# A fused attention, Mamba and routed-MLP kernel: a hint on the image loop's closing branch, one instruction for the summed counts, and new slots for the side work

### Which function is being tuned?

```python
x = softmax((Wq x + bq)^T (Wk x + bk) / sqrt(C)) applied to (Wv x + bv), + x     # attention over 1024 tokens
m = mamba(ln(t), forward) + mamba(ln(t) reversed, backward)                      # t: the tokens of x
t = t + m + mlp(ln(m))                                                           # leaky relu
w = ln(t) @ wr + br                       # one weight for each token
kept = the 1023 tokens of largest w       # ties go to the lower index
t = t + ln(t) + (w * (gelu(ln(t) @ w1 + b1) @ w2 + b2) for the kept tokens, else 0)
```

### What does the change do?

Three things change. The loop gets `hint_back_edge=True`: the first instruction of each iteration on each engine then names the place of the loop's closing branch and its target. The three counts are added by one `tensor_reduce` into a new tile `rank`, so one instruction and one semaphore hand-over go. And most of the slots change; the work that they place does not, nor do the step's own instructions.

```diff
-    AT_YT = (4, 68, 132, 196)
-    AT_GATE = ((6, 6), (89, 98), (157, 164), (202, 202))
-    AT_CONV = ((6, 6, 6, 6), (74, 76, 89, 90), (152, 152, 153, 155), (204, 205, 205, 206))
-    AT_TAPS = ((18, 19, 21), (86, 95, 98), (152, 153, 154), (206, 207, 208))
-    AT_XC = (19, 95, 159, 210)
-    AT_ZKEEP = (21, 97, 167, 168)
-    AT_CSTORE = (24, 100, 162, 221)
+    AT_YT = (4, 74, 133, 196)
+    AT_GATE = ((7, 18), (102, 104), (139, 143), (202, 220))
+    AT_CONV = ((6, 6, 7, 19), (83, 87, 88, 92), (141, 143, 145, 150), (201, 204, 205, 207))
+    AT_TAPS = ((31, 31, 34), (90, 98, 99), (155, 155, 155), (210, 214, 219))
+    AT_XC = (31, 99, 155, 218)
+    AT_ZKEEP = (32, 100, 156, 157)
+    AT_CSTORE = (44, 97, 179, 220)
...
-    AT_MT = (24, 29)
-    AT_T1OLD = 18
+    AT_MT = (33, 37)
+    AT_T1OLD = 29
...
-    AT_RANK = (207, 210, 216, 219, 222, 226, 230, 235)
-    AT_WK = 239
-    AT_HID = (208, 211, 215, 221, 224, 224, 226, 226)
-    AT_GELU = (210, 223, 224, 227)
-    AT_FFN = (231, 234, 236, 239, 240, 240, 241, 241)
-    AT_T3 = (245, 246)
-    AT_OUT = 244
-    AT_OUTKEEP = 247
-    AT_STORE = 253
+    AT_RANK = (202, 205, 205, 209, 209, 209, 212, 217)
+    AT_WK = 223
+    AT_HID = (198, 199, 200, 200, 204, 204, 205, 208)
+    AT_GELU = (201, 203, 205, 207)
+    AT_FFN = (211, 212, 214, 214, 216, 233, 238, 241)
+    AT_T3 = (224, 245)
+    AT_OUT = 245
+    AT_OUTKEEP = 248
+    AT_STORE = 251
...
+        rank = sb("rank", [P, NB])
...
-                            dve.tensor_tensor(heavier[:, 1, :], heavier[:, 0, :], heavier[:, 1, :], ALU.add
+                            dve.tensor_reduce(rank[:], heavier[:].rearrange("p a b -> p b a"), AX.X, ALU.add
                                               ).then_inc(summed, 1)
                             dve.wait_ge(summed, 1)
-                            dve.tensor_tensor(heavier[:, 2, :], heavier[:, 1, :], heavier[:, 2, :], ALU.add
-                                              ).then_inc(summed, 1)
-                            dve.wait_ge(summed, 2)
-                            dve.scalar_tensor_tensor(w_kept[:], heavier[:, 2, :], float(KEPT), w_col[:], ALU.is_lt, ALU.mult
+                            dve.scalar_tensor_tensor(w_kept[:], rank[:], float(KEPT), w_col[:], ALU.is_lt, ALU.mult
                                                      ).then_inc(w_kept_made, 1)
...
-        with nc.Fori(1, B - 1) as image:
+        with nc.Fori(1, B - 1, hint_back_edge=True) as image:
```

More of the change, by code:

```diff
@@ L46, in conv_attn_mamba_mod_kernel @@
     DB, YA, Y, X = 0, 2, 4, 6
-    AT_YT = (4, 68, 132, 196)
-    AT_SKIP = (6, 75, 146, 201)
-    AT_GATE = ((6, 6), (89, 98), (157, 164), (202, 202))
-    AT_CONV = ((6, 6, 6, 6), (74, 76, 89, 90), (152, 152, 153, 155), (204, 205, 205, 206))
-    AT_PROJ = (13, 76, 145, 200)
-    AT_PROJKEEP = (16, 81, 147, 201)
-    AT_TAPS = ((18, 19, 21), (86, 95, 98), (152, 153, 154), (206, 207, 208))
-    AT_XC = (19, 95, 159, 210)
-    AT_Z = ((20, 22), (96, 97), (161, 165), (167, 167))
-    AT_ZKEEP = (21, 97, 167, 168)
@@ L59, in conv_attn_mamba_mod_kernel @@
[L59 to L71, removed]
@@ L72, in conv_attn_mamba_mod_kernel @@
-    AT_UKEEP = (56, 123, 184, 247)
-    AT_CSTORE = (24, 100, 162, 221)
-    AT_XT = 3
[L76 to L97, removed]
-    AT_MT = (24, 29)
@@ L100, in conv_attn_mamba_mod_kernel @@
-    AT_B2 = (110, 111)
-    AT_T1OLD = 18
[L102 to L108, removed]
+    AT_YT = (4, 74, 133, 196)
+    AT_SKIP = (6, 83, 139, 203)
+    AT_GATE = ((7, 18), (102, 104), (139, 143), (202, 220))
+    AT_CONV = ((6, 6, 7, 19), (83, 87, 88, 92), (141, 143, 145, 150), (201, 204, 205, 207))
+    AT_PROJ = (25, 81, 148, 200)
+    AT_PROJKEEP = (29, 80, 148, 205)
@@ new lines, in conv_attn_mamba_mod_kernel @@
+    AT_TAPS = ((31, 31, 34), (90, 98, 99), (155, 155, 155), (210, 214, 219))
+    AT_XC = (31, 99, 155, 218)
+    AT_Z = ((32, 32), (99, 100), (155, 155), (156, 156))
+    AT_ZKEEP = (32, 100, 156, 157)
+    AT_ROWS = ((34, 35), (102, 104), (161, 163), (219, 221))
+    AT_ROWKEEP = (35, 106, 166, 223)
+    AT_M = ((21, 22), (107, 107), (166, 167), (224, 224))
+    AT_MKEEP = (26, 113, 170, 228)
+    AT_B = (37, 112, 168, 227)
+    AT_BKEEP = (41, 114, 170, 231)
+    AT_DT = (38, 112, 170, 230)
@@ new lines, in conv_attn_mamba_mod_kernel @@
+    AT_DTCUT = (43, 114, 175, 235)
+    AT_DTEXP = (40, 114, 174, 233)
+    AT_DTLN = (43, 115, 174, 235)
+    AT_DTMAX = (51, 118, 180, 241)
+    AT_U = (54, 120, 181, 243)
+    AT_UT = (54, 120, 180, 243)
+    AT_UKEEP = (57, 122, 184, 246)
+    AT_CSTORE = (44, 97, 179, 220)
+    AT_XT = 3
+    AT_XTOK = 11
+    AT_Q = (10, 12)
+    AT_QKEEP = 12
+    AT_K = (16, 20)
+    AT_KKEEP = 25
+    AT_V = (26, 26)
+    AT_VKEEP = 29
+    AT_S = (30, 31, 48, 48, 57, 57, 69, 69, 82, 86, 101, 102, 114, 115, 122, 122)
@@ new lines, in conv_attn_mamba_mod_kernel @@
+    AT_MAX = (38, 52, 63, 75, 89, 106, 119, 127)
+    AT_EXP = (35, 50, 60, 72, 90, 105, 116, 126)
+    AT_PT = (41, 52, 63, 76, 89, 110, 119, 127)
+    AT_PTKEEP = (42, 50, 63, 76, 94, 109, 117, 130)
+    AT_RINV = (44, 54, 67, 77, 102, 112, 122, 134)
+    AT_PV = (45, 45, 54, 54, 67, 67, 80, 80, 94, 98, 112, 112, 120, 120, 131, 131)
+    AT_T1 = (50, 59, 70, 85, 102, 116, 123, 137)
+    LN_STATS = {0: (103, 144), 1: (34, 36), 2: (162, 166)}
+    LN_AGGR = {0: (111, 152), 1: (73, 75), 2: (163, 166)}
@@ L109, in conv_attn_mamba_mod_kernel @@
+    LN_POW = {0: 151, 1: 79, 2: 166}
+    LN_APPLY = {0: (156, 161), 1: (99, 105), 2: (167, 175)}
+    LN_TURN = {0: 175, 1: 136, 2: 183}
+    LN_KEEP = {0: 179, 1: 134, 2: 182}
+    AT_MT = (33, 37)
+    AT_B2 = (60, 108)
+    AT_T1OLD = 29
+    AT_W1 = (139, 139, 141, 144)
+    AT_HID1 = (139, 146)
+    AT_LEAKY = (144, 151)
+    AT_W2 = (150, 151, 151, 155)
+    AT_T2 = 158
+    AT_BASE = (178, 194)
+    AT_W = (188, 195)
     AT_WKEEP = 194
     AT_WTURN = 196
-    AT_WCOL = 206
-    AT_RANK = (207, 210, 216, 219, 222, 226, 230, 235)
@@ L113, in conv_attn_mamba_mod_kernel @@
-    AT_WK = 239
-    AT_HID = (208, 211, 215, 221, 224, 224, 226, 226)
-    AT_GELU = (210, 223, 224, 227)
-    AT_FFN = (231, 234, 236, 239, 240, 240, 241, 241)
-    AT_T3 = (245, 246)
-    AT_OUT = 244
-    AT_OUTKEEP = 247
-    AT_STORE = 253
+    AT_WCOL = 200
+    AT_RANK = (202, 205, 205, 209, 209, 209, 212, 217)
[4 more added lines that the diff above has]
+    AT_T3 = (224, 245)
```

### What did one profiled run look like?

How to read it: one execution, slowest core, us unless ns; L and a number is a source line. 1 busy time by engine, 2 the same in 40 slices (tenths; PEclk the granted TensorE clock), 3 DMA queues, 4 the chain that set the end, 5 groups by cost and what they waited for, 6 DMA issues and landing times. The chain is left out here.

```text
span 8849.6 us, 152951 instructions
## 1 busy us (share of the span) xinstructions
PE 7997.2 (90%) x53760; PEld 6225.3 (70%) x53760; DVE 7757.0 (88%) x10187; ACT 7411.5 (84%) x12928; POOL 7282.2 (82%) x5965
## 2 busy tenths in 40 slices
PE   6899999999999999999999999999999999999987
PEld 4677777777766777777777767777777776777765
DVE  3898889898888988898989989888989888989886
ACT  4888888898888888888988888888889888888875
POOL 2888888888888888888888888888888888888885
PEclk8999999999999999999999999999999999999998
DMA  1222222222222222222222222222222222222221
GB/s 42 68 71 74 71 69 69 69 69 71 71 71 68 66 74 71 71 70 67 69 72 71 70 69 66 73 68 72 71 66 69 73 71 70 70 68 69 71 71 36
DMA packets 321433, 605.44 MB, mean 68 GB/s; under 512 B 40962, under 2 KB 43715, under 8 KB 320579
## 3 DMA queue, kind: packets, MB, share of 16 engines
q1 hardware_dynamic: 320578, 594.31, 21.6%
HBM read 556.42 MB, written 20.97 MB: 65 GB/s over the span
## 5 line engine op out<-in xcount | busy, mean ns | idle before, releaser
L974 POOL TENSOR_TENSOR g<-h,c_all 128x1024 f32<-128x1024 f32 x2048 | 4899.6, 2392 | 1146.8 <-DVE h L1057 696.3
L783 ACT ACTIVATE da<-dt,a_neg 128x512 f32<-128x512 f32 x4096 | 2784.3, 713 | 250.8 <-DVE h L1057 244.7
L469 PE MATMUL ps<-ident,ub 128*128 128x128 f32 x16384 | 2426.2, 279 | 568.4 <-DVE h L1057 540.1
L1057 DVE TENSOR_TENSOR_SCAN h<-da,ps 128x512 f32<-128x512 f32 x2048 | 2412.6, 1207 | 458.7 <-issue 184.6
L469 PEld LDWEIGHTS ps<-ident,ub 128*128 128x128 f32 x16384 | 1889.3, 143 | 1161.2 <-DVE h L1057 573.7
L1057 DVE TENSOR_TENSOR_SCAN h<-da,h,ps 128x512 f32<-128x512 f32 x2048 | 2527.1, 1266 | 190.6 <-PE ps L469 117.6
L795 ACT ACTIVATE ub<-u_tok,b_tok 128x256 f32<-128x256 f32 x5120 | 2248.4, 497 | 456.6 <-PE ps L469 253.4
L473 PE MATMUL ps<-ident,g 128*128 128x128 f32 x16384 | 2286.5, 276 | 6.8 <-POOL g L974 6.6
L473 PEld LDWEIGHTS ps<-ident,g 128*128 128x128 f32 x16384 | 1915.7, 142 | 490.6 <-issue 473.9
L960 POOL TENSOR_SCALAR ub<-u_tok,b_tok 128x256 f32<-128x256 f32 x3072 | 1625.8, 538 | 189.6 <-DVE u_tok L1145 112.6
L772 ACT ACT_TABLE_LOAD x510 | 654.3, 1283 | 9.0
(11 more groups left out here) (124 smaller groups left out, 9363.3 us busy)
## 6 DMA issues: line engine op xcount, KB each, us to landing
c_all<-c_rows SPq DMA_DIRECT2D x2048, 256.0 KB, 3.2
x_in<-in_x SPq DMA_DIRECT2D x32, 512.0 KB, 4.1
t_old<-t SPq DMA_DIRECT2D x32, 512.0 KB, 3.2
out<-tile_b SPq DMA_DIRECT2D x32, 512.0 KB, 4.2
c_rows<-rows SPq DMA_DIRECT2D x128, 32.0 KB, 1.6
w_conv<-in_conv_rows SPq DMA_DIRECT2D x1, 512.0 KB
f_w<-in_f_w SPq DMA_DIRECT2D x2, 256.0 KB
hid<-in_in_proj SPq DMA_DIRECT2D x1, 256.0 KB
```

The lines of the kernel that those rows point to most:

```text
L469: return nc.tensor.transpose(o, src, ident[:])
L783: act.activation(da[:, n % 2, half, :], dt[:, slot, half, :], ACT.Exp, scale=a_neg[:, r, half, s:s + 1]).then_inc(da_made, 1)
L974: pool.tensor_tensor(g[:, n % 2, :, :], h[:, n % 2, :, at:at + BANK], c_all[:, n % RING, :].unsqueeze(1).to_broadcast([P, NH, BANK]), ALU.mult
L1057: dve.tensor_tensor_scan(h[:, n % 2, half, at:at + BANK], da[:, n % 2, half, :], ps[:, DB + half, :], before, ALU.mult, ALU.add).then_inc( ...
```

### How fast was the old version?

| | us |
|---|---|
| median of 3 runs | 8853.92 |
| the profiled execution's own time | 8851.37 |
| its span, first to last instruction | 8849.6 |
| one image of the loop, first scan to first scan | about 269.6 |

### What happened to the run time?

Faster: a run takes 1.8% less time than it did.

The changed kernel takes 8696.2 us (median of four runs, 8685.4 to 8697.6) against 8855.6 for the kernel before on the same chip: a ratio of 0.982, 95% interval 0.981 to 0.983, some 159 us less. The forecast was 8660.

A forecast was written before the change was run, and what follows sets the result against it. DVE was taken as the bound, busy 242.2 of 270.3 us an image. From 8851.4: -90 (hint) - 10 (summed counts) - 130 (places) + 31 (stacking) + 6 (store) = -193, so 8658, stated as 8660 us; range 8470 to 8800.

The forecast's parts named there:

- The hint: Loop's closing branch: shorter gaps at 29 taken branches save 93 us, the added control instruction costs 3; net -90 us.
- the gap left over: DVE's idle time at the loop's end behind a hinted branch: 3.0 us expected, from 6.2.
- The summed counts: Rank's sum on DVE: one reduction replaces two additions, the instruction behind inherits the wait for POOL; -10 us.
- The places: New slots: less waiting in `tied` and taps -130 us, stacking +31, later image store +6.
- the one from waiting saved to time: DVE's `tied` and taps: 5.3 us an image of waiting saved, 80% carried into time, -130 us; bound -164.
- The slot rule: Rank counts: behind a step's second scan `tied` waits for POOL's `g`; behind the first, `g` is over.
- The stacking: Steps 49 to 54: counts, `AT_HID` and `AT_GELU` crowd, ACT tight in 50 and 51; 1 us an image, +31 us.
- the slow rival: `AT_HID` pairs in PE's queue wait for gelus and hold flips for DVE's scans; +301 us, 8928 us; chance 0.10.
- The prediction's own sign of being wrong: DVE idle in steps 49 to 54 with PE or ACT named ahead of its scans.
- the rival that the places give nothing: Five more steps with little DVE side work, POOL the bound: 3.7 us an image, some 113 us; 8771 us; chance 0.15.
- At nothing: Edits costed at 0: one table load less, POOL additions, POOL's wait for a row of C gone (0 to 43 us).
- The store's 6 us: Image's end: `AT_OUTKEEP` one ACT step later delays the store, holding the loop-end barrier 0.2 us an image, +6 us.

The follow-up runs named there:

- e1: Kernel before with the loop hint alone: 8774.05 us against 8851.53, ratio 0.9914.
- e2: Kernel before with the three counts summed by one reduction, at its old slot 239, nothing else: 8833.08 us, ratio 0.9977.
- e3: Kernel before with the change's new slots alone, without hint and summed counts: 8776.91 us, ratio 0.9910.
- e7: Kernel before with hint, summed counts and the eight rank counts spread to slots 208 to 236, other places old: 8754.52 us, ratio 0.9887.
- e5: Kernel before with only the eight rank counts spread to slots 208, 212 to 236, behind first scans: 8853.48 us against 8853.59, ratio 1.0000.
- e8: Kernel before with only the eight rank counts crowded as in the change (slots 208 to 225): 8852.27 us against 8855.09, ratio 0.9997.
- e4: Kernel before with `tied` reading one SBUF input, the index condition left out: 8673.33 us, ratio 0.9799.
- e11: Kernel before with hint, summed counts and one-input `tied` (no index condition), all places old: 8589.81 us, ratio 0.9703.
- e9: The change with one-input `tied`, the index condition left out: 8616.60 us, ratio 0.9732 to the kernel before.
- e10: The change with the old places up to slot 127, new ones from 128 on: 8714.24 us, ratio 0.9835 to the kernel before.
- e12: The change with the first rank count moved from slot 202 to 205, beside the next two: 8640.93 us, ratio 0.9761 to the kernel before.
- e6: The change with its new slots only from 198 on, all others old: 8672.39 us, ratio 0.9794 to the kernel before.

### Why was the prediction right, and where not?

The direction and the range held; the forecast was 36 us too fast.

*The hint*, forecast -90, measured -77 (e1). The mechanism is shown: the gap at the branch and TensorE's branch instruction fall together, and 71 of the 77 us are that gap. The term that was mis-sized is the gap left over, 3.0 us in the forecast, 3.8 in e1 and 3.7 in the change: a hinted branch on TensorE still takes 368 ns, and the barrier without a branch had 3.26 in the change. The Trainium skill's sentence on a purely sequential prefetch ("Runtime: NRT & Kernel Launch", "Instruction fetch mechanics") would have made it nothing; for a loop with a hint the measurement says otherwise (3651 to 368 ns).

*The summed counts*, -10 forecast, -18 measured (e2). The forecast lies just outside the interval. That `w_kept` takes over the wait was right, that it takes all of it was not: 1.13 us in e2 and 0.94 in the change, where the second addition had 2.25.

*The places*, -130 + 31 + 6 = -93 forecast; -75 alone (e3), 58 behind hint and sum (8696 against e7). The step that failed is the one from waiting saved to time. The saving itself was larger than its bound: by my count `tied` and the taps lose 7.6 us an image, not 5.3. The forecast then carried 80% of it into the time, from DVE's busy share of the whole image (90%). The runs show rates from none (e5, e8) to all (e4, -178 for 177), and for the new places a quarter to a third (58 to 75 of 7.6 x 31 = 236). As far as these runs show, what sets the rate is what the other engines do in those steps. Where DVE alone is full, all is won (e4); where PE has to wait for scans and its clock falls, the gain goes (e8). And 4.1 of the 7.6 us are the taps', which don't show in the time between e11 and e9.

*The slot rule* inside that step was wrong. I had read from the earlier trace rows that counts behind the first scan are safe. Spread by that rule they gave nothing (e5). The kernel before speaks against it too: by my count its counts at slots 207 and 235, behind the second scan, take 0.38 and 0.52 us. What the change does is crowding: behind the first of a group POOL has run dry (in image 10 of the change it then waits 1.68 us for a scan ahead of its next `g`).

*The stacking*, 1 us, was right in its place and too small. Steps 48 to 51 take 19.8 us instead of 16.2. Of that 1.2 us is in the short images too, which hold more work there; the rest is 4.8 us more in each of the long ones, 2.4 us for an image in the mean, some 75 us in all. It is the chain of the slow rival, `AT_HID` in PE's queue with ACT's gelu and the flips behind, but started by one `tied` and lengthened by the clock, which the forecast left out. The prediction's own sign of being wrong stands in the long image: DVE is idle ahead of its scans, 0.89 us with PE named and 1.92 that no row names. The evidence lies in e9, e10 and e12: e9 and e12 bring these steps to full clock and win more than DVE's rows do, and e10 parts the wait from the clock.

*Light steps*: the rival that the places give nothing priced them at 3.7 us an image. In the change steps 0 to 47 are 3.4 us longer than before by my count, so the size is near, but POOL is not the reason. In steps 16 to 31, which are 2.7 us longer, it is busy for 56.8 of 66.2 us; and over steps 0 to 47 DVE's idle time that ends with POOL's `g` falls from 2.0 to 0.4 us, while that which ends with PE rises from 13.9 to 19.3. The loss moves with the places, to steps 32 to 47 in e10 and 48 to 51 in e6. What makes it stays open.

*At nothing*: POOL's wait for a row of C went as predicted, and nothing that I can see came of it. The store's 6 us did not show: the gap at the loop's end is 3.7 us with its new place and 3.8 with the old one (e1).

The single parts add up to 170 us, the change gives 159; with intervals of about 12 us on each, that difference isn't told from none. In the profiled executions it hides two larger terms of opposite sign. The places alone have 4 long images among 28 (e3) and the change 14, some 1.7 us an image more; and beside the new places the sum saves more than alone, as steps 52 to 59 are 2.1 us shorter in the change than in e3.

### What carries over to other kernels?

Look for DVE instructions with two SBUF inputs whose largest time is several times their smallest: the whole excess can be a wait for GpSimd. A form with one input was worth more here than any choice of place that was tried: behind hint and sum, 165 us (e7 to e11) against 58 for the places of the change and 114 for those of e12. But it left out the condition on the index; a form with one input that keeps it was not tried. Don't turn a saved wait into time by the engine's busy share of the whole; read the stretch in which it lies, and whether TensorE keeps its clock there. And compare single iterations: two lengths in turn point to a near collision, which moving one instruction by a step can undo (55 us).

### What had not been expected of the hardware

Whether one instruction starts within 0.02 us of another engine's or 0.7 us ahead of it makes 5 us of difference in an image: 2.15 by the wait and 2.64 by TensorE's clock, which stands at 0.50 for the 5.5 us behind 3.44 us of idle time and at 1.00 behind 1.28. It does not fall every time: in two images of e10 it stays at 1.00 behind 3.44 and 3.47 us. A hinted branch still takes 0.37 us on TensorE, while those of the other engines take 0.05 to 0.08.
